# Cross-attention with a ring of three PSUM banks for the row maxima and its denominators sent through DRAM, and an earlier count of landed expert weights

**Trace summary.** The page is one execution under the profiler, slowest core; times in us unless marked ns, Lnnn a source line. Parts: engine busy times, 40 slices in busy tenths (PEclk is TensorE's granted clock), DMA queues, the critical chain, the costliest instruction groups (busy, mean ns, idle before and its releaser), DMA issues. The chain is left out here.

```text
span 2676.0 us, 32225 instructions
## 1 busy us (share of the span) xinstructions
PE 2055.6 (77%) x8472; PEld 1308.5 (49%) x8472; DVE 1267.2 (47%) x2379; ACT 828.6 (31%) x1522; POOL 1030.3 (38%) x1019
## 2 busy tenths in 40 slices
PE   4759999999432599997193999659999999779970
PEld 2412222222221355554192999648787878635430
DVE  6968878876554011111531677843333333211225
ACT  1115555555100122221012445213333333224313
POOL 2322222222377444444441121144545444324433
PEclk9969999999555799999555555559999999889985
DMA  5443323331004799999688998395101000184449
GB/s 154 161 100 64 73 63 64 72 66 40 27 24 153 202 295 305 300 296 234 181 253 191 232 224 185 99 337 205 46 1 47 0 16 0 62 284 90 87 71 180
DMA packets 280850, 367.21 MB, mean 137 GB/s; under 512 B 35813, under 2 KB 183749, under 8 KB 280773
## 3 DMA queue, kind: packets, MB, share of 16 engines
q1 hardware_dynamic: 233252, 290.39, 38.6%
q0 software_dynamic: 34720, 63.34, 11.7%
q10 hardware_dynamic: 12800, 12.58, 1.4%
HBM read 261.22 MB, written 105.04 MB: 137 GB/s over the span
## 5 line engine op out<-in xcount | busy, mean ns | idle before, releaser
L759 DVE TENSOR_REDUCE sm_negm<-sm_ps_m 128x1 f32<-128x512 f32 x512 | 326.1, 680 | 108.7 <-PE sm_ps_m L643 107.2
L732 ACT ACTIVATE sm_P<-sm_ps_s 128x1024 f32<-128x1024 f32 x256 | 248.2, 1021 | 188.3 <-PE sm_ps_s L652 186.9
L643 PE MATMUL sm_ps_m<-sm_K,sm_Q 105*128 105x512 bf16 x512 | 204.2, 400 | 58.8 <-DVE sm_negm L759 23.4
L2430 POOL TENSOR_TENSOR dn_wp<-dn_w,dn_wm 128x1024 fp32r<-128x1024 f32 x64 | 154.2, 2410 | 244.7 <-DVE dn_wm L2371 244.7
L2315 PE MATMUL dn_ps_g<-dn_dT,dn_wp 128*128 128x512 f32 x768 | 187.2, 393 | 28.2 <-POOL dn_wp L2430 28.1
L2301 PE MATMUL dn_ps_o<-dn_wdp,dn_hp 128*128 128x512 f32 x768 | 184.9, 390 | 5.4 <-DVE dn_hp L2391 5.4
L2385 DVE TENSOR_TENSOR dn_h<-dn_g,dn_ps_u 128x512 f32<-128x512 f32 x64 | 44.0, 687 | 305.2 <-ACT dn_g L2347 305.2
L2315 PE MATMUL dn_ps_u<-dn_dT,dn_wp 128*128 128x512 f32 x768 | 184.5, 389 | 0.0
L1545 PE MATMUL m0e_ps_g<-m0e_wgu,m0e_xeT 128*128 128x384 f32 x512 | 176.6, 488 | 0.0
L2315 PEld LDWEIGHTS dn_ps_g<-dn_dT,dn_wp 128*128 128x128 f32 x768 | 145.5, 190 | 60.0 <-issue 27.9
L643 PEld LDWEIGHTS sm_ps_m<-sm_K,sm_Q 105*128 105x128 bf16 x512 | 49.5, 97 | 232.4 <-DVE sm_negm L759 185.6
(11 more groups left out here) (346 smaller groups left out, 3883.9 us busy)
## 6 DMA issues: line engine op xcount, KB each, us to landing
m0e_wgu<-in_L_ffn_wg SPq DMA_DIRECT2D x64, 384.0 KB, 6.6
m0e_wgu<-in_L_ffn_wu SPq DMA_DIRECT2D x64, 384.0 KB, 7.8
m0e_wdn<-in_L_ffn_wd SPq DMA_DIRECT2D x64, 384.0 KB, 6.6
mx_D<-scr_nm SPq DMA_DIRECT2D x8, 2048.0 KB, 19.1
sm_Q<-scr_qs SPq DMA_DIRECT2D x192, 64.0 KB
sm_K<-scr_ks SPq DMA_DIRECT2D x192, 64.0 KB
mx_qs<-scr_xT SPq DMA_DIRECT2D x24, 512.0 KB
mx_ks<-scr_xT SPq DMA_DIRECT2D x24, 512.0 KB
```

The lines of the kernel that those rows point to most:

```text
L643: nc.tensor.matmul(ps_m[:, k % 2, :], Q[0:MAXROW, u, h, t * P:t * P + P], Kk[0:MAXROW, u, h, :], start=True, stop=True).then_inc(m_scored, 1)
L732: nc.scalar.activation(Pe[:, 2 * (s % 2) + hp, :, :], ps_s[:, hp, :, :], ACT.Exp)\
L759: nc.vector.tensor_reduce(negm[:, u % 2, k:k + 1], ps_m[:, k % 2, :], AX.X, ALU.max, negate=True).then_inc(m_read, 1)
L2430: nc.gpsimd.tensor_tensor(wp[:, u, 1], w[:, :, :, bass.ds(P * ic, P)], wm[:], ALU.subtract)\
```

**Starting point.**

| | before |
|---|---|
| median of 3 runs | 2678.26 us (2673.29 to 2686.69) |
| profiled execution | 2677.69 us, span 2676.0 us |
| mean granted TensorE clock | 0.827 |
| TensorE busy, whole span | 2055.6 us (77%) |
| VectorE busy, whole span | 1267.2 us (47%) |
| maxima of attention, first to last matmul | 172.6 to 650.8 us |
| 350 to 410 us: TensorE, VectorE, ScalarE busy of 60 us | 55.39, 48.15, 32.60 us |
| granted clock from 230 to 650 us | 1.00 |
| last experts' gate and up matmuls | 2357.1 to 2584.6 us |

**Reference program.**

```python
# first block: cross-attention, 16 heads of 16 channels, 512 target and 512 source columns
q, k, v = Wq @ layernorm(x) + bq, Wk @ ctx + bk, Wv @ ctx + bv
dot  = einsum('bhdt,bhds->bhts', q, k) / sqrt(16)
dot  = mask * dot - (1 - mask) * 1e6
amap = softmax(dot, axis=-1) * mask
x = x + tanh(g_xattn[0]) * einsum('bhts,bhds->bhdt', amap, v)
...
# last block: a dense FFN and 8 experts of which each token takes 2
g = einsum('th,ehm->tem', moe_in, we_gate)
u = einsum('th,ehm->tem', moe_in, we_up)
eo = einsum('tem,emh->teh', gelu_tanh(g) * u, we_down)
moe_out = einsum('te,teh->th', aff, eo)
...
```

**Change tried.** The maxima use three PSUM banks in turn. The turned maxima and the selected numerators no longer have a bank of their own: they take places 4 and 13 of the 18 places of a step in the same ring, and the next user of a bank waits for the reader of the place three before. The selecting matmuls for the denominators go, and the four reciprocals on 128x128 too: SyncE stores the denominator rows of each chunk to DRAM, loads a pair of chunks' as 128x32, VectorE takes one reciprocal of that, and SyncE stores it and loads it back broadcast to 128x512. The selection of the numerators moves to the third quarter of the odd step, and their product to half 6, between its last four maxima. In the last experts the count of landed weights follows two experts behind the issue.

```diff
@@ -467,6 +467,20 @@
     mask8 = io["mask"].rearrange("b a t -> (b a) t")
     RING = 4
     NI = NN // 2
+    BANKS = 3
+    TURN_AT, PICK_AT = HC, 3 * HC + 1
+    def place(k):
+        return k + (k >= HC) + (k >= 3 * HC)
+    def bank(at):
+        return at % BANKS
+    def maximum_at(at):
+        return at - (at > TURN_AT) - (at > PICK_AT)
     with ExitStack() as ctx:
         r = Room(nc, ctx, "sm")
         Q = r.sb("Q", [P, RING, GH, T], BF16)
@@ -481,12 +495,12 @@
         rden = r.sb("rden", [P, T])
         tmb = r.sb("tmb", [P, 2, T])
         res = r.sb("res", [P, 2, T])
-        dsel = r.sb("dsel", [P, 2, P])
+        dens = r.sb("dens", [P, GH * 2 * T // P])
+        rdens = r.sb("rdens", [P, GH * 2 * T // P])
         sel = r.sb("sel", [P, 2, P])
-        ps_m = r.ps("ps_m", [P, 2, 512])
+        ps_m = r.ps("ps_m", [P, BANKS, 512])
         ps_s = r.ps("ps_s", [P, 2, 2, 512])
         ps_o = r.ps("ps_o", [P, 512])
-        ps_x = r.ps("ps_x", [P, 512])
         made = r.sem("made")
         stacked = [r.sem(f"stacked{u}") for u in range(RING)]
         m_scored = r.sem("m_scored")
@@ -503,6 +517,9 @@
         valued = r.sem("valued")
         o_copied = r.sem("o_copied")
         den_out = r.sem("den_out")
+        den_in = r.sem("den_in")
+        rden_out = r.sem("rden_out")
+        rden_in = r.sem("rden_in")
         reciped = r.sem("reciped")
         picked = r.sem("picked")
         num_read = r.sem("num_read")
@@ -528,20 +545,15 @@
         @block.gpsimd
         def _(pool):
-            nc.gpsimd.memset(dsel[:], 0.0).then_inc(made, 1)
             nc.gpsimd.memset(sel[:], 0.0).then_inc(made, 1)
             nc.gpsimd.memset(Vg[:], 0.0).then_inc(made, 1)
-            pool.wait_ge(made, 3)
+            pool.wait_ge(made, 2)
             for q in range(2):
-                v = dsel[:, q, 64 * q:64 * q + 64].rearrange("p (j d) -> p j d", j=GH)
-                nc.gpsimd.affine_select(out=v, in_=v, compare_op=ALU.not_equal, fill=1.0, base=-HD,
-                                        pattern=[[-32, GH], [0, HD]], channel_multiplier=1).then_inc(made, 1)
                 v = sel[:, q, 64 * q:64 * q + 64].rearrange("p (j d) -> p j d", j=GH)
                 nc.gpsimd.affine_select(out=v, in_=v, compare_op=ALU.not_equal, fill=1.0, base=0,
                                         pattern=[[-32, GH], [-1, HD]], channel_multiplier=1).then_inc(made, 1)
-            pool.wait_ge(made, 7)
+            pool.wait_ge(made, 4)
             def step(j, g, u):
                 q = j - 1
@@ -614,6 +626,26 @@
                     sp.dma_start(tmb[:, b, :], mask8[bass.ds(g - 1, 1)].broadcast_to([P, T]))\
                       .then_inc(tm_loaded[b], 16)
+                if u % 2 == 1 and within(j, 5, NN + 4):
+                    i = 2 * g + u // 2 - 2
+                    sp.wait_ge(reciped, i + 1)
+                    if within(i, 1, NI):
+                        sp.sem_inc(apart, 1)
+                        sp.wait_ge(num_read, i)
+                    sp.dma_start(S["rden"].rearrange("h (a c) -> (h a) c", a=P // 8), rdens[:]).then_inc(rden_out, 16)
+                    sp.wait_ge(rden_out, 16 * i + 16)
+                    sp.dma_start(rden[:], S["rden"].unsqueeze(1).broadcast_to([8, HD, T])).then_inc(rden_in, 16)
+                if within(j, 3, NN + 3):
+                    c, q = (u - 3) % 4, (u - 3) % 2
+                    sp.wait_ge(o_copied, j - 2)
+                    sp.dma_start(S["den"][GH * q:GH * q + GH],
+                                 O[HD:P:32, c, :]).then_inc(den_out, 16)
+                if u % 2 == 0 and within(j, 4, NN + 4):
+                    sp.wait_ge(den_out, 16 * (j - 2))
+                    sp.dma_start(dens[:], S["den"].rearrange("h (a c) -> (h a) c", a=P // 8)).then_inc(den_in, 16)
                 q = j + 2
                 if within(q, RING, NN):
                     sp.wait_ge(scored, 8 * q - 24)
@@ -632,15 +664,32 @@
         @block.tensor
         def _(pe):
-            pe.wait_ge(made, 7)
+            pe.wait_ge(made, 4)
+            def bank_read(n, g, u, at):
+                at -= BANKS
+                if at == PICK_AT:
+                    if u % 2 == 1 and within(n, 5, NN + 4):
+                        pe.wait_ge(num_read, 2 * g + u // 2 - 1)
+                        return
+                    at -= BANKS
+                if at == TURN_AT:
+                    if within(n - 1, 0, NN):
+                        pe.wait_ge(m_copied, n)
+                        return
+                    at -= BANKS
+                if at >= 0:
+                    pe.wait_ge(m_read, GH * HC * n + maximum_at(at) + 1)
+                elif not isinstance(n, int) or n > 0:
+                    pe.wait_ge(m_read, GH * HC * (n - 1) + maximum_at(at + GH * HC + 2) + 1)
             def maximum(n, g, u, k):
                 h, t = k // HC, k % HC
                 if k == 0:
                     pe.wait_ge(stacked[u], STACK * g + STACK)
-                if not isinstance(n, int) or n > 0 or k >= 2:
-                    pe.wait_ge(m_read, GH * HC * n + k - 1)
-                nc.tensor.matmul(ps_m[:, k % 2, :], Q[0:MAXROW, u, h, t * P:t * P + P],
+                bank_read(n, g, u, place(k))
+                nc.tensor.matmul(ps_m[:, bank(place(k)), :], Q[0:MAXROW, u, h, t * P:t * P + P],
                                  Kk[0:MAXROW, u, h, :], start=True, stop=True).then_inc(m_scored, 1)
             def scores(n, w, s, hp, turn):
@@ -689,32 +738,21 @@
                     if s == 0 and within(j - 1, 0, NN):
                         pe.wait_ge(m_read, GH * HC * j)
-                        if u % 2 == 0 and within(j, 6, NN + 4):
+                        if within(j, 0, NN):
+                            bank_read(j, g, u, TURN_AT)
+                        nc.tensor.transpose(ps_m[0:GH * HC, bank(TURN_AT), 0:P], negm[:, (u - 1) % 2, :], ident[:])\
+                          .then_inc(m_turned, 1)
+                    if s == HC - 2 and u % 2 == 1 and within(j, 5, NN + 4):
+                        if within(j, 0, NN):
+                            bank_read(j, g, u, PICK_AT)
+                        elif within(i, 1, NI):
                             pe.wait_ge(num_read, i)
-                        elif u % 2 == 1 and within(j, 5, NN + 4):
-                            pe.wait_ge(reciped, 4 * i + 4)
-                        elif j >= 2:
-                            pe.wait_ge(m_copied, j - 1)
-                        nc.tensor.transpose(ps_x[0:GH * HC, 0:P], negm[:, (u - 1) % 2, :], ident[:]).then_inc(m_turned, 1)
-                    if s == 1 and within(j, 4, NN + 4):
-                        if within(j - 1, 0, NN):
-                            pe.wait_ge(m_copied, j)
-                        elif u % 2 == 0:
-                            pe.wait_ge(num_read, i)
-                        if u % 2 == 0:
-                            pe.wait_ge(o_copied, 2 * i + 2)
-                            for q in range(2):
-                                last = nc.tensor.matmul(ps_x[:], dsel[:, q, :], O[:, 2 * (u // 2 % 2) + q, :],
-                                                        start=(q == 0), stop=(q == 1))
-                            last.then_inc(den_out, 1)
-                        elif within(j, 5, NN + 4):
-                            pe.wait_ge(reciped, 4 * i + 4)
-                            for q in range(2):
-                                last = nc.tensor.matmul(ps_x[:], sel[:, q, :], O[:, 2 * (u // 2 % 2) + q, :],
-                                                        start=(q == 0), stop=(q == 1))
-                            last.then_inc(picked, 1)
+                        pe.wait_ge(o_copied, 2 * i + 2)
+                        for q in range(2):
+                            last = nc.tensor.matmul(ps_m[:, bank(PICK_AT), :], sel[:, q, :], O[:, 2 * (u // 2 % 2) + q, :],
+                                                    start=(q == 0), stop=(q == 1))
+                        last.then_inc(picked, 1)
             steps(pe, step)
@@ -735,13 +773,13 @@
                         act.wait_ge(valued, HC * (j - 3) + HC)
                         if within(j - 3, 4, NN):
-                            act.wait_ge(picked, 2 * g + (u - 3) // 2 - 1)
+                            act.wait_ge(num_read, 2 * g + (u - 3) // 2 - 1)
                         nc.scalar.activation(O[:, (u - 3) % 4, :], ps_o[:], ACT.Copy).then_inc(o_copied, 1)
                     if half == 1 and within(j - 1, 0, NN):
                         act.wait_ge(m_turned, j)
                         if within(j - 1, 2, NN):
                             act.wait_ge(m_split, j - 2)
-                        nc.scalar.activation(mrow[:, (u - 1) % 2, :], ps_x[0:GH * HC, 0:P], ACT.Copy)\
+                        nc.scalar.activation(mrow[:, (u - 1) % 2, :], ps_m[0:GH * HC, bank(TURN_AT), 0:P], ACT.Copy)\
                           .then_inc(m_copied, 1)
             steps(act, step)
@@ -756,26 +794,23 @@
```

(29 more changed lines are left out.)

**After the run.** New time over old: 0.967, so faster.

The changed kernel takes 2592.99 us (2587.33 to 2598.79), the one before, over the four runs now there, 2682.36 us: ratio 0.967, 95% interval 0.964 to 0.971. By the medians that is 89 us less. The forecast was 2610 us, in a range of 2582 to 2648 us.

What follows compares the result with a forecast made beforehand. TensorE's own work was taken to bound the even attention step, plus the turned maxima's return. Fourteen pairs at 4.2 us give 59, the last experts 12: 2678 - 59 - 12 = 2607 us; predicted 2610, between 2582 and 2648.

Steps and rivals of the forecast that it cites:

- 0.5 for the transfers: Attention, steady pair of chunks: 0.5 us added for four dependent denominator transfers in SyncE's order, behind 14 loads.
- The wait for a bank goes: Each attention quarter of 3.14 us: a third bank ends TensorE's wait of about 0.4 us for a maximum to be read.
- The denominators leave both engines: Even chunk of 16.21 us: 1.8 us of TensorE and four VectorE reciprocals of 0.95 us go.
- This addition: Even chunk: the turned maxima's return through two small transfers raises TensorE's 11.1 us to 11.8 us.
- The odd step: Odd chunk, about 14.5 us: falls to 14.2, keeping 1.8 us of selection and gaining a bank wait of about 1.3.
- The four transfers just fit: Attention: denominators make four dependent transfers in SyncE's order, behind 14 loads of about 0.47 us each, and just fit.
- The strongest way to a slower kernel: Attention: transfers of 4 to 5 us each delay maxima, a pair rises to 32 us, time 2684 us; slower 0.04.
- The last experts: Start of last experts: counting weights after the third expert frees TensorE 15 us sooner, of which 12 was taken.
- the first four chunks and the drain: Both ends of attention: shorter waits in the first four chunks pay for the longer drain.

**Why the prediction was right, and where its terms were off.**

The main cause of the measured 89 us is the even step of attention, which fell from 16.20 to 11.45 us. The 89 us have three sources. Two were run alone: moving only the denominators through DRAM, with two banks kept, brought the even step to 12.69 us and the kernel 51 us down, and the early count of landed expert weights brought 17 us. The ring of three banks was not run alone; its share is what is left, 19 us if the kernel before is put at 2679.23 us, its median beside these runs, and 22 at 2682.36. Its steps agree: from the denominators alone to the whole change each even step lost another 1.24 us and each odd one 0.05 (1.3 us x 14 pairs = 18 us).

The terms of the forecast added up to 2607 us, and 2593 was measured. Of the 14 us between, about 8 are attention, where a steady pair of an even and an odd step takes 25.9 us instead of 26.5 (26.0 and 0.5 for the transfers), and about 5 the last experts, where 12 us had been forecast. In attention two misses partly cancelled, which is luck: the even step was put 0.35 us too high and the odd one 0.24 too low.

**The wait for a bank goes.** The forecast said that with two banks TensorE waits about 0.4 us in each quarter for a maximum to be read, and that a third bank ends this, since four reads take about 2.56 us and TensorE's own work 2.74. The direction was right: the quarter fell from 3.14 to 2.84 us. The size was a little off: TensorE is now busy without a gap (11.45 of 11.45 us of an even step), so its own work is 2.84 us, not 2.74, and the wait was 0.3 us, not 0.4. With the reciprocals gone but two banks kept, the quarter stayed at 3.15 us, so it is the bank and not the load of the reciprocals that held it. The Trainium skill, "PSUM — Partial Sum Buffer", section "Summary: rules for kernel authors", asks for a read while a matmul runs to be on a different bank, or at least a different quadrant, guarded by semaphore by bank. Both kernels do so by bank; the traces show what this costs here with two banks: 0.3 us of TensorE in a quarter.

**The denominators leave both engines.** The forecast took away 1.8 us of TensorE and four reciprocals of 0.95 us, between which maxima wait. Moving the denominators alone took 16.20 - 12.69 = 3.5 us from the even step: 1.8 for the matmuls and 1.7 for the reciprocals, since two quarters of 4.0 us became 3.15. These are the values of three quarters of an even step of the kernel before, 4.0 us apart:

```profile
416.93 1.06 PE L664 MATMUL sm_ps_o<-sm_P,sm_Vg 128*32 128x512 f32 x8
...
420.93 1.06 PE L664 MATMUL sm_ps_o<-sm_P,sm_Vg 128*32 128x512 f32 x8
...
424.93 1.06 PE L664 MATMUL sm_ps_o<-sm_P,sm_Vg 128*32 128x512 f32 x8
```

That the reciprocals cost by VectorE's time was tried the other way too: put back beside the ring of three banks, with nothing reading them, they cost 2.44 us in each even step and 36 us in all. Their own durations sum to 3.8 us, but VectorE's busy time rose by only 2.8 us, since neighbouring instructions overlap.

**The turned maxima were expected to hold the even step at 11.8 us; they did not.** TensorE's own work had been put at 11.1 us, and 0.7 us were added for the turned maxima, which return through two small transfers before the scores that use them. This addition was the term that failed. The step is 11.45 us, four quarters of 2.84 and 0.1, with no wait for the returning rows, although their second transfer took 2.9 us instead of 2.0.

**The odd step gains nothing.** Forecast 14.2 us, measured 14.44 (before 14.49). Four quarters fell by 0.3 us each, and, as forecast, the third maximum of the last quarter now waits until VectorE has read the numerators out of its bank: 4 x 2.84 + 0.1 + 1.8 leaves 1.2 us for this wait, against 1.3 in the forecast. What the ring gives, it takes back here.

**The four transfers just fit.** The denominators are stored to DRAM and loaded, and their reciprocals are stored and loaded back, each transfer waiting for the one before. The forecast said that they just fit, and added 0.5 us a pair; nothing of this was paid in most steps, so that a pair fell by 4.8 us where 4.2 had been forecast. But "just" was literal. With VectorE's product of the numerators put one place earlier, so that it needs the reciprocals 1.3 us sooner, VectorE waited for them, the odd steps rose to 14.7 to 15.1 us, and the median rose by 4 us, within the spread of runs. With reciprocals that come in good time the odd steps should have fallen, since the bank with the numerators is then free sooner. In the kernel as changed, they land about 0.1 us before their use, by an estimate from the distance between issue and use. The strongest way to a slower kernel, transfers of 4 to 5 us each, did not come about. From issue to the issue that waits for it, the store of the denominators took 415.81 - 412.53 = 3.3 us, that of the reciprocals 427.82 - 425.06 = 2.8, and the last load 3.6 us to its use where VectorE waited for it:

```profile
412.53 0.52 SPq L643 DMA_DIRECT2D scr_den<-sm_O  x1
...
415.81 0.34 SPq L648 DMA_DIRECT2D sm_dens<-scr_den  x1
...
419.58 0.34 DVE L807 RECIPROCAL sm_rdens<-sm_dens 128x32 f32<-128x32 f32 x1
...
425.06 0.36 SPq L636 DMA_DIRECT2D scr_rden<-sm_rdens  x1
427.82 0.65 SPq L638 DMA_DIRECT2D sm_rden<-scr_rden  x1
```

Part of the tightness is SyncE's order and not the transfers: VectorE has the reciprocals at 419.92 us, and their store is issued 5.1 us later, behind ten loads of the next queries and keys. Whether the order could be changed was not tried.

The Trainium skill, "DMA: Bandwidth & Descriptors", section "Anatomy of one DMA — SWDGE (gpsimd) path", gives a fixed part of about 2.0 us for one DMA on GpSimd's path. The trace of the kernel before agrees (2.0 us for 12 KB on that path); the one of the changed kernel does not, with 2.9 us for the same transfer. The transfers of the denominators and reciprocals, on SyncE's queue, take 2.8 to 3.6 us.

**The last experts.** SyncE used to count the first expert's weights only after all 24 issues; counting after the third expert was forecast to save 12 us, and 17 were measured with this part alone (12 to 22). In the whole change TensorE's wait fell from 16.95 us to 1.33, and the trace of before allowed 15; the 3 us of caution were not needed, since the stage's gate and up matmuls took the same time (227 us).

**Start and end of attention.** The forecast put the first four chunks and the drain, the steps after the last maxima, at nothing together. From the first maximum to the first even step with denominators it was 0.4 us less, from the last turn of maxima to the last statistics 0.9 us more, so that this held.

**What was not the change.** The profiled executions differ by 90.4 us, of which attention's end accounts for 62 us and the start of the last experts for 16. About half of the rest lies in the first experts, whose code is the same: their gate-and-up matmuls span 353.9 us before and 347.4 after. Over all six kernels profiled here this span went from 347.4 to 359.5 us, with the DMA engines full (share 1.04 to 1.05). The kernel with the early count alone, whose code is that of the kernel before up to the last experts, took 359.5 us. So the span varies by several us without a change, and a median with its interval is the measure and not the difference of two profiles.

**What to carry to other kernels.**

Count the banks between a producer and its reader by time: with two, a producer that makes two results close together waits even for a reader with time to spare; three let a steady reader (2.56 us in a quarter of 2.84) keep up without a wait. Before a rare result with a slower reader is put into the same ring, work out who needs its bank next: here it cost 1.2 us each time. A small result that is computed widely only because of its layout (512 columns of repeated denominators, 3.8 us) can be computed narrowly (32 columns, 0.34 us) and spread by DMA, if the round trip fits into the steps that lie between. Here its four transfers take 8.8 us when nothing stands between them, as at the end of attention (612.50 to 621.34 us), and 19 us in the steady steps (412.53 to 431.60), where SyncE and VectorE reach each of them only in their order among other work. These are the rows of the end:

```profile
612.50 0.50 SPq L643 DMA_DIRECT2D scr_den<-sm_O  x1
614.19 0.32 SPq L648 DMA_DIRECT2D sm_dens<-scr_den  x1
...
616.30 0.33 SPq L636 DMA_DIRECT2D scr_rden<-sm_rdens  x1
617.72 0.62 SPq L638 DMA_DIRECT2D sm_rden<-scr_rden  x1
621.34 0.75 DVE L813 SCALAR_TENSOR_TENSOR sm_res<-sm_ps_m,gate,sm_rden 128x512 f32<-128x512 f32 x1 [5.14 <-DMA sm_rden<-scr_rden]
```

That suggests to place the issue of a dependent transfer as early in its queue as its data allow; no run tried it.

**What the runs showed of the hardware.**

A reciprocal on VectorE costs by its columns: 0.94 us for 128, 0.34 for 32, which gives an estimate of (0.94 - 0.34) / 96 = 6 ns a column, against 0.69 us for a whole row maximum over 512.

The same store of 16 KB from VectorE's reciprocals to DRAM took 617.72 - 616.30 = 1.4 us from issue to the issue that waits for it at the quiet end of attention, and 2.8 us in the steady steps. The store of the denominators took 614.19 - 612.50 = 1.7 us at the end and 3.3 in a steady step. What makes the difference was not tried.

One odd step of the changed kernel took 17.01 us instead of 14.44. There the store of the reciprocals took 3.2 us instead of 2.8 (its issue alone 1.09 instead of 0.36), the reciprocals came 0.83 us late, TensorE stood idle for 1.94 us, twice its usual 1.01, and then its granted clock fell below full speed for a few microseconds; these are stretches from 322 to 334 us, with the clock as the third number from the end:

```profile
316.06 0.28 PE L743 MATMUL sm_ps_m<-ident,sm_negm 128*16 128x128 f32 x1
...
319.22 1.09 SPq L636 DMA_DIRECT2D scr_rden<-sm_rdens  x1
322.42 0.65 SPq L638 DMA_DIRECT2D sm_rden<-scr_rden  x1
...
326.25 0.75 DVE L813 SCALAR_TENSOR_TENSOR sm_res<-sm_ps_m,gate,sm_rden 128x512 f32<-128x512 f32 x1 [0.83 <-DMA sm_rden<-scr_rden]
327.06 0.60 PE L692 MATMUL sm_ps_m<-sm_K,sm_Q 105*128 105x512 bf16 x2 [1.94 <-DVE sm_res L813]
...
333.07 0.28 PE L743 MATMUL sm_ps_m<-ident,sm_negm 128*16 128x128 f32 x1
```

```profile
322.00:326.00 4.00, 3.13 (x10) 1.10 (x10) 1.37 (x3) 1.49 (x2) 0.95 (x2) 1.00 0.20 71
326.00:330.00 4.00, 2.94 (x12) 0.61 (x13) 2.16 (x4) 0.45 (x1) 2.52 (x2) 0.74 0.43 131
330.00:334.00 4.00, 4.00 (x20) 1.30 (x19) 2.95 (x5) 2.76 (x4) 0.00 (x0) 0.84 0.77 107
```

The clock has two levels, 2.4 and 1.2 GHz, and 0.74 is a mean of both. It happened in one step of 28. A transfer late by less than a microsecond came with 2.6 us more, of which 0.9 us is the longer wait; the rest lies behind it, where TensorE ran at the lower clock. That the idle time brought the clock down is read from this order only; no run tried it.
